# Cross-attention with an FP4 feed-forward on eight cores: w_v's load moved up, a second PSUM bank for the feed-forward of tiles 0 and 1, and rearranged engine programs

### Which function is being tuned?

```python
# x (8, 512, 256), ctx (8, 1024, 256), mask (8, 512, 1024), all f32 but the mask; 16 heads of 16
q, k, v = proj(layernorm(x), w_q, b_q), proj(ctx, w_k, b_k), proj(ctx, w_v, b_v)
p = softmax(where(mask == 0, -1e9, q @ k.T / 4))        # per head, 512 x 1024
x = x + (p @ v) @ w_o.T + b_o
h = fp4_linear(layernorm(x), w_gate), fp4_linear(layernorm(x), w_up)     # 256 -> 704, twice
x = x + fp4_linear(silu(h[0]) * h[1], w_down)           # 704 -> 256

def fp4_quant_dequant(x):      # both operands of every fp4_linear, blocks of 16 along the last axis
    scale = maximum(max(abs(block)) / 6, 1e-12)
    return grid[searchsorted(mid, abs(block / scale))] * sign(block) * scale
```

### What does the change do?

`w_v` is loaded on ScalarE's queue ahead of the second half of `ctx` (two pieces of it). TensorE's first items are rearranged: three more zero products, `v(3)` and the turning of `x` come before the last quarter of `k`. Squares of `k` and `q` can be done by VectorE, and four of them are. The magnitude pass (`_magn`) of weight pieces 2 to 5, of `x` tile 0 and of the first part of `h` tile 0 goes from one ScalarE pass to two VectorE passes. The centring of `x` tiles 2 and 3 goes from VectorE to ScalarE, with the sign turned round. What is left of tiles 0 and 1 after attention takes two banks (6 is `o_ps`, 7 is `bankM`) and no longer only `bankM`. The order of the calls of all three engines changes throughout.

```diff
-              ("tq", 1), ("gu", 1, 0), ("th", 0, 0), ("th", 0, 1), ("dn", 0), ("gu", 1, 1), ("gu", 1, 2), ("th", 1, 0), ("th", 1, 1),
-              ("dn", 1)]
+              ("tq", 1), ("gu", 1, 0), ("th", 0, 1), ("th", 0, 0)]
...
+    TAIL = {("dn", 0): (6, None), ("gu", 1, 1): (7, None), ("gu", 1, 2): (6, ("dn", 0)), ("th", 1, 0): (7, ("gu", 1, 1)),
+            ("th", 1, 1): (6, ("gu", 1, 2)), ("dn", 1): (6, ("th", 1, 1)), ("op", 2): (2, None), ("op", 3): (3, None),
...
+    CENTRED = (2, 3,)
+    BY_VECTOR = {("h", 0, 0), ("w", 2), ("w", 3), ("w", 4), ("w", 5), ("x", 0)}
...
+        def squared(eng, dst, src):
+            if eng is nc.scalar:
+                return nc.scalar.activation(dst, src, ACT.Square)
+            return nc.vector.tensor_tensor(dst, src, src, ALU.mult)
...
-            for u in range(4):
+            def load_ctx(u):
                 load(cT[:, u // 2, 1, 256 * (u % 2):256 * (u % 2) + 256], io["ctx"][u // 2, 1][:, 256 * (u % 2):256 * (u % 2) + 256], ctx_loaded[u][1])
+
+            for u in range(2):
+                load_ctx(u)
             load(wv[:], io["w_v"], wv_loaded)
+            for u in range(2, 4):
+                load_ctx(u)
...
+            def centred_here(t):
+                act.wait_ge(mv2_ready, t + 1)
+                nc.scalar.activation(xq[:, t, :], x2[:, t, :], ACT.Identity, bias=mv2[:, t, 0:1], scale=-1.0).then_inc(centred_by_scalar[t], 1)
...
             gate(1, 0)
...
+            keep_turned(eng, 0, 1)
             keep_turned(eng, 0, 0)
+            centred_here(2)
+            centred_here(3)
             x_magn(2)
+            gate(1, 1)
...
+            def magnitude(name, m, v):
+                behind(name)
+                chained(name, nc.vector.tensor_scalar(m.bitcast(i32), v.bitcast(i32), 0x7F800000, None, ALU.bitwise_and))
+                behind(name)
+                chained(name, nc.vector.tensor_scalar(m, m, 1.0, MAGIC, ALU.max, ALU.mult))
...
             first_k(0, 0)
+            zero_products(3)
             first_k(0, 1)
+            beside("v", 3)
             first_k(1, 0)
+            first_x_turned()
             first_k(1, 1)
-            first_x_turned()
+            first_q(0)
+            first_q(1)
+            beside("nk", 0, 0)
             first_k_norms()
-            beside("v", 3)
-            first_q(1)
-            first_q(0)
-            beside("nk", 0, 0)
...
-            beside("dn", 0)
-            beside("gu", 1, 1)
+            tail("dn", 0)
+            tail("gu", 1, 1)
             tail("tq", 2)
-            beside("gu", 1, 2)
+            tail("gu", 1, 2)
```

More of the change, by code:

```diff
@@ L131, in tail_bank, with bank_of @@
             u = TAIL[use][0]
-            return score[:, u, :] if u < RING else o_ps[:]
+            return score[:, u, :] if u < RING else o_ps[:] if u == RING else bankM[:]
+        def bank_of(use):
+            return tail_bank(use) if use in TAIL else bankM[:]
         x_loaded = [sem(f"x_loaded{u}") for u in range(HF)]
@@ L167, in build @@
             sem(n) for n in ("mv2_ready", "rstd2_ready", "rscale_ready", "x_scaled", "x_magnitude", "xq_ready", "x2_centred", "eps2_added"))
+        centred_by_scalar = {t: sem(f"centred_by_scalar{t}") for t in CENTRED}
         gate_done, h_scaled, h_magnitude, hq_ready = (sem(n) for n in ("gate_done", "h_scaled", "h_magnitude", "hq_ready"))
@@ L275, in biased, with k00_square, k1_square, q0_square @@
             return nc.vector.tensor_scalar(dst, src, bias, None, ALU.add)
+        def squared(eng, dst, src):
+            if eng is nc.scalar:
+                return nc.scalar.activation(dst, src, ACT.Square)
+            return nc.vector.tensor_tensor(dst, src, src, ALU.mult)
+        def k00_square(eng):
+            eng.wait_ge(k_high[0][0], 1)
+            squared(eng, ksq[:, 0, :], th[:, 0, :].bitcast(f32)).then_inc(k_squared[0][0], 1)
+        def k1_square(eng, h):
+            eng.wait_ge(k_high[1][h], 1)
+            if h == 0:
+                filled(eng, ("nk", 0, 0))
+            else:
+                eng.wait_ge(nk01_filled, 1)
+            squared(eng, ksq[:, h, :], th[:, h, :].bitcast(f32)).then_inc(k_squared[1][h], 1)
+        def q0_square(eng, a):
+            eng.wait_ge(q0_high[a], 1)
+            squared(eng, qsq[:, a, :], qh[:, 0, a, :].bitcast(f32)).then_inc(q0_squared[a], 1)
+        def q_square(eng, m, hf):
+            eng.wait_ge(q_high[m, hf], 1)
+            before = {(1, 0): (0, 0), (0, 1): (1, 0), (1, 1): (0, 1)}[m, hf]
+            filled(eng, ("nq",) + before)
+            squared(eng, qsq[:, 0, :], tqh[:].bitcast(f32)).then_inc(q_squared[m, hf], 1)
         def keep_xt0(eng, c):
@@ L547, in gate @@
                 else:
-                    act.wait_ge(beside_filled, max(BI["th", t - 2, 0], BI["th", t - 2, 1]) + 1)
+                    for i in range(2):
+                        filled(act, ("th", t - 2, i))
                     nc.scalar.activation(hg, bank[:, 0:n], ACT.Silu).then_inc(gate_done, 1)
-            k0_high_of(eng, 0)
-            k0_square(1)
+            keep_xt0(eng, 1)
+            keep_xt0(eng, 0)
+            k01_square()
             k0_high_of(eng, 1)
-            keep_xt0(eng, 1)
-            k0_square(0)
+            q0_high_of(eng, 0)
+            q0_square(eng, 0)
             q0_high_of(eng, 1)
-            q0_square(1)
-            q0_high_of(eng, 0)
-            q0_square(0)
+            q0_square(eng, 1)
             exp(0, 0)
@@ L729, in pass_of, with w_magnitude_here, x_magnitude_here, h_magnitude_here @@
                     return nc.vector.scalar_tensor_tensor(v, m, MAGN, v, ALU.max, ALU.subtract)
-                return nc.vector.scalar_tensor_tensor(blocks_of(v), blocks_of(v), -1.0, each(sc), ALU.mult, ALU.mult)
+                return nc.vector.scalar_tensor_tensor(blocks_of(v), blocks_of(v), sign, each(sc), ALU.mult, ALU.mult)
+            def magnitude(name, m, v):
[3 more added lines that the diff above has]
+                chained(name, nc.vector.tensor_scalar(m, m, 1.0, MAGIC, ALU.max, ALU.mult))
+            def w_magnitude_here(k):
+                if k >= 2:
+                    dve.wait_ge(w_taken, k - 1)
+                raw = piece(k)[2]
+                magnitude(("w", k), qm[:, k % 2, 0:raw.shape[1]], raw)
+            def x_magnitude_here(t):
+                magnitude(("x", t), qx[:, t % 2, :], xq[:, t, :])
+            def h_magnitude_here(t, i):
+                lo, hi = parts_of(t)[i]
+                magnitude(("h", t, i), qt[:, t % 2, lo:hi], hid[:, t % 2, lo:hi])
             def weight(k, step):
@@ L735, in weight @@
                     dve.wait_ge(wgu_loaded[k] if k < NWP else wd_loaded[k - NWP], 16)
-                elif step == 4:
-                    dve.wait_ge(w_magnitude, k + 1)
+                elif step == 4 and k in W_SCALAR:
+                    dve.wait_ge(w_magnitude, W_SCALAR.index(k) + 1)
                 elif step == 6:
@@ L745, in weight @@
                 ins = pass_of(step, raw, qm[:, k % 2, 0:raw.shape[1]], wsc[:, b:b + nb], wrs[:, b:b + nb], (1.0 / 6.0, UNTIE))
-                if step == 3:
+                if step == 3 and k in W_SCALAR:
                     ins.then_inc(w_scaled, 1)
@@ L756, in x_round @@
                     dve.wait_ge(rscale_ready, t + 1)
-                if step == 4:
-                    dve.wait_ge(x_magnitude, t + 1)
+                if step == 4 and t in X_SCALAR:
+                    dve.wait_ge(x_magnitude, X_SCALAR.index(t) + 1)
+                elif step == 0 and t in CENTRED:
+                    dve.wait_ge(centred_by_scalar[t], 1)
                 elif step == 0:
-                    dve.wait_ge(x2_centred, t + 1)
+                    dve.wait_ge(x2_centred, [u for u in range(TT) if u not in CENTRED].index(t) + 1)
                 else:
                     behind(("x", t))
-                ins = pass_of(step, xq[:, t, :], qx[:, t % 2, :], qsc[:, t, 0:nb], qrs[:, t, 0:nb], (rscale[:, t, 0:1], rscale[:, t, 1:2]))
-                if step == 3:
+                ins = pass_of(step, xq[:, t, :], qx[:, t % 2, :], qsc[:, t, 0:nb], qrs[:, t, 0:nb], (rscale[:, t, 0:1], rscale[:, t, 1:2]), 1.0 if t in CENTRED else -1.0)
+                if step == 3 and t in X_SCALAR:
                     ins.then_inc(x_scaled, 1)
@@ L777, in h_round @@
                             evacuated(dve, ("gu", t, ch))
-                elif step == 4:
-                    dve.wait_ge(h_magnitude, h_rank(t, i))
+                elif step == 4 and (t, i) in H_SCALAR:
+                    dve.wait_ge(h_magnitude, H_SCALAR.index((t, i)) + 1)
                 else:
@@ L782, in h_round @@
                 ins = pass_of(step, hid[:, t % 2, lo:hi], qt[:, t % 2, lo:hi], qsc[:, t, bs], qrs[:, t, bs], (1.0 / 6.0, UNTIE))
-                if step == 3:
+                if step == 3 and (t, i) in H_SCALAR:
                     ins.then_inc(h_scaled, 1)
@@ L928, in hidden_gate @@
                 dve.wait_ge(gate_done, gate_rank(t, ch))
```

(221 more changed lines are left out.)

201 lines of the change are left out of this document (87 added, 114 removed), and 8 rows, old and new, of the table TAIL.

### Where does the old version spend its time?

One profiled execution on the slowest core, in us unless ns is written; L12 is line 12 of the kernel. 1 busy time (PEld: TensorE's weight loads), 2 busy tenths in 40 slices (PEclk: granted clock), 3 DMA queues, 4 the chain that ended last, 5 costly groups with the idle time before them and its releaser, 6 DMA issues.

```text
span 140.3 us, 3309 instructions; the slowest of 8 cores (137.1 to 140.3 us)
## 1 busy us (share of the span) xinstructions
PE 124.2 (89%) x1281; PEld 71.3 (51%) x1281; DVE 106.6 (76%) x278; ACT 96.5 (69%) x135; POOL 12.0 (9%) x36
## 2 busy tenths in 40 slices
PE   6759999799998998897998899999999869999970
PEld 2346664445654653454653454545457334457750
DVE  2025777598888584468999988989888999999940
ACT  0404717979996999999999999999940227653400
POOL 4021000000373000000002120000001400000000
PEclk9968999999999999999999999999999999999996
DMA  4795979965446023143600000000000100000021
GB/s 134 143 278 178 164 258 301 313 213 136 117 99 262 2 56 74 25 113 83 257 5 0 5 0 0 5 0 7 0 0 0 40 0 0 0 5 2 0 82 44
DMA packets 7539, 11.93 MB, mean 85 GB/s; under 512 B 1120, under 2 KB 4448, under 8 KB 7520
## 3 DMA queue, kind: packets, MB, share of 16 engines
q1 hardware_dynamic: 6656, 10.62, 26.9%
q10 hardware_dynamic: 864, 1.05, 2.7%
HBM read 7.47 MB, written 0.52 MB: 57 GB/s over the span
## 4 chain that ended last, share of the span: by engine, by line
PE 45%; ACT 13%; DVE 12%; DMA 11%; SPq 10%; issue 5%; POOL 2%; DVEq 0%; ACTq 0%; POOLq 0%
PE score L1314 18%; PE o_ps L1314 13%; PE bankM L1314 12%; ACT prob L517 12%; DMA xres<-x 10%; SPq L355 4%; SPq L346 3%; SPq L337 2%; DMA ql<-tql 1%; DVE stat L793 1%; PE score L1352 1%; ACT mask_in L522 1%; DVE tql L828 1%; DVE tqh L275 1%; DVE xq L725 1%
## 5 line engine op out<-in xcount | busy, mean ns | idle before, releaser
L517 ACT ACTIVATE prob<-score,bsh 128x1024 f32<-128x1024 f32 x64 | 67.1, 1127 | 6.1 <-DVE bsh L857 3.8
L1314 PE MATMUL o_ps<-prob,v_aug 128*17 128x256 f32 x512 | 32.9, 381 | 1.4 <-ACT prob L517 1.4
L1314 PE MATMUL score<-qh,kS 32*128 32x256 f32 x256 | 20.1, 328 | 1.5 <-ACT prob L517 1.1
L1314 PEld LDWEIGHTS score<-qh,kS 32*128 32x128 f32 x256 | 12.3, 182 | 14.6 <-ACT prob L517 10.9
L1314 PEld LDWEIGHTS o_ps<-prob,v_aug 128*17 128x17 f32 x512 | 12.7, 97 | 13.5 <-ACT prob L517 2.7
L1314 PE MATMUL score<-ql,kS 32*128 32x256 f32 x256 | 16.7, 275 | 0.0
L1314 PEld LDWEIGHTS score<-ql,kS 32*128 32x128 f32 x256 | 12.5, 184 | 0.0
L1314 PE MATMUL bankM<-wguT,xqT 128*128 128x512 f32 (+1 forms) x24 | 11.1, 583 | 0.9 <-DVE xq L945 0.6
L1314 PE MATMUL score<-wguT,xqT 128*128 128x512 f32 (+1 forms) x20 | 8.8, 571 | 0.0
L793 DVE BATCH_NORM_STATS2 stat<-xres 128x6 f32<-128x256 f32 x4 | 1.5, 417 | 8.2 <-DMA xres<-x 8.2
L1314 PE MATMUL score<-cT,wk 128*128 128x256 f32 x16 | 5.4, 495 | 2.5 <-DMA cT<-ctx 2.5
(11 more groups left out here) (167 smaller groups left out, 220.5 us busy)
## 6 DMA issues: line engine op xcount, KB each, us to landing
mask_in<-mask SPq DMA_DIRECT2D x4, 512.0 KB, 4.4
wgu_raw<-w_gate_up SPq DMA_DIRECT2D x4, 352.0 KB, 5.6
kS<-th SPq DMA_DIRECT2D x8, 128.0 KB, 3.1
kS<-tl SPq DMA_DIRECT2D x8, 128.0 KB, 3.7
wd_raw<-w_down SPq DMA_DIRECT2D x2, 384.0 KB, 9.0
qh<-tqh SPq DMA_DIRECT2D x12, 64.0 KB, 2.2
ql<-tql SPq DMA_DIRECT2D x12, 64.0 KB, 2.1
wq<-w_q SPq DMA_DIRECT2D x2, 257.0 KB, 6.6
```

What stands on the lines that cost most here:

```text
L517: nc.scalar.activation(prob[:, t % NPROB, 2 * p:2 * p + 2, :], score[:, u:u + 2, :], ACT.Exp, scale=SCALE, bias=bsh[:, hf, m, 2 * a + p:2 ...
L1314: return nc.tensor.matmul(out, lhsT, rhs, start=start, stop=stop, skip_group_check=shared)
```

### How long did it take before?

| what | value |
|---|---|
| time, median of three | 143.03 us |
| profiled execution, its own time | 142.01 us |
| its span on the slowest core (8 cores: 137.1 to 140.3) | 140.3 us |
| busy: PE, PEld, DVE, ACT, POOL | 124.2, 71.3, 106.6, 96.5, 12.0 us |
| 64 exps (L517) | 67.1 us, 1,127 ns each |
| granted TensorE clock on that core | 0.98 of full speed |

### What was predicted before the run?

Limits taken: waits for shifts and x's turning at the start, ScalarE then TensorE in attention, VectorE behind it. Gains 0.8 + 1.0 + 0.7 = 2.5 us gave 140.5 us; with new waits 141.0 us, range 138.8 to 143.4.

### Did it help?

New time over old: 0.974, so faster.

The changed kernel takes 139.09 us (median of four runs, 138.05 to 139.79) against 142.81 us for the kernel before in the same comparison: ratio 0.974, 95% interval 0.968 to 0.980. The profiled execution took 138.68 us, its span on the slowest core is 136.9 us (8 cores: 135.2 to 136.9). All medians, ratios and intervals are of executions in which no die ran slowed, and a ratio can differ by up to 0.4% from the quotient of two medians.

What follows compares the result with a forecast made beforehand.

Steps and rivals of the forecast that it cites:

- new waits: Whole kernel: new fixed orders bring some new waits, moving the likeliest time from 140.5 to 141.0 us.
- from 60 to 80 us ScalarE has no gap: Attention: over 4 us less ScalarE work, but only TensorE's 2.1 us idle can be won; 1.0 us counted.
- VectorE pays up to 7.8 us: Mostly early: eight VectorE passes of 704 to 768 columns, priced by 0.34 us for 256 columns.
- The way named for the other side: Attention: added VectorE passes make bankM items late and stop TensorE; 2 us lost, about 143.8 us; slower given 0.13.
- the start gains 0.8 us: Start: turning x before k's last quarter saves q's branch about 1 us, less some for later ctx; 0.8 us gained.
- behind attention VectorE is the limit: Behind attention: VectorE gives up two centrings and a copy pair, 1.25 us; 0.7 us won after a handover wait.
- The word on the bank: Behind attention: second bank lets tile 1's gate and up products start before readout, but VectorE remains the limit.

### Why was the prediction wrong?

The forecast was 141.0 us, 1.4% faster, with a range of 138.8 to 143.4. The kernel took 139.09 us and is 2.6% faster (139.09 against 142.81 us, ratio 0.974, 0.968 to 0.980). The direction was right and the time lies in the range; the size of the gain was forecast at about half. That the total came into the range is in part luck, as its terms missed both ways: 0.8 us gained at the start, 1.0 in attention and 0.7 behind it were forecast, less 0.5 for new waits; measured in the median core were 0.8 lost, 2.5 won and 1.15 won.

**The main cause.** In the median core attention became 2.5 us shorter (82.0 to 79.5 us), because TensorE, with the same 76.5 us of work, idles 3.0 us in it and not 5.4. This takes both parts of the change together, the magnitude passes moved from ScalarE to VectorE and the new order of all engines:

| order | passes by | time | attention, median core | without the exps' wait behind the load of x |
|---|---|---|---|---|
| old | ScalarE | 1.000 | 82.0 us | 81.0 us |
| old | nobody (left out for four weight pieces) | 0.999 | 81.2 us | 80.4 us |
| old | VectorE | 1.016 | 84.3 us | 83.0 us |
| new | ScalarE | 0.989 | 81.5 us | 81.5 us |
| new | VectorE | 0.974 | 79.5 us | 79.5 us |

The last column takes out one wait. In the old order VectorE waits for the load of x's second half while the bank that TensorE needs next is not yet emptied, and an exp then waits for its scores: 0.6 to 2.0 us in seven of eight cores before the change, up to 3.5 us in other kernels of that order. In the new order the bank is emptied first, and in 32 core records this wait is seen once, with 0.4 us. This explains about 1 us of the 2.5; it is read from the traces, and no run moves this item alone. The rest of the gain, 1.5 us, comes with the passes: in the new order attention is 2.0 us longer when ScalarE does them, and then, that wait aside, half a microsecond longer than in the old order.

**Step: from 60 to 80 us ScalarE has no gap, so taking over 4 us of passes and squares from it wins about 1.0 us of TensorE's idle time.** This step failed, in both directions. In the old order a relieved ScalarE wins nothing in the time: with the four weight passes left out on every engine the kernel took 142.27 us (ratio 0.999), and the last two stretches of attention took 20.29 and 17.99 us in the median core against 20.28 and 18.00. ScalarE at 20.00 of 20 us looked like the limit and was not alone in it: the two passes that fall into these stretches stand where TensorE has no gap either (busy 6.86 of 6.86 us around the first of them), and 1.7 of its 2.1 us of idle time there lie ahead of them. In the new order the six passes are worth 1.5% of the time: put back on ScalarE, the kernel took 141.42 us and attention 2.0 us more, and behind two of the passes TensorE waited 0.95 and 0.90 us for an exp. The sum held one term for the relief and none for the order; worse, it took half a microsecond off for "new waits" that a new order would bring. What the passes are worth depends on the order, so the two can't be summed.

**Step: VectorE pays up to 7.8 us for the two passes of four weight pieces, mostly where it has room.** The price was too high: a pass of 704 columns took 0.52 and 0.53 us, one of 768 columns 0.54 and 0.56, so eight took 4.3 us. The error was to scale 0.34 us for 256 columns in proportion; the same kind of pass takes 0.29 us at 256 and 0.52 at 704, so that 448 more columns cost 0.23 us. The rounding passes, with two tensors read, take 0.42 us at 256 columns and 0.88 us at 704, 0.46 us for the same 448. The Trainium skill, in "VectorE: DVE Perf Modes", section "What auto-detection actually checks", has the engine take its two-port mode where a single source and the destination lie in SBUF, and its table of tiers, in the section "The perf-mode tier table", has f32 `tensor_scalar` at 2x. By that rule a one-source pass costs about half per column, and the trace agrees.

**The way named for the other side: VectorE's added passes make what TensorE waits for late, 143.8 us.** This mechanism exists and was priced too low. In the old order it made the kernel 1.6% slower (145.32 us), and attention 2.0 us longer beside the wait behind the load of x. What kept it out of the changed kernel is the new order. The chance given to it rested on VectorE's share of busy time, which was 90% in both orders in that stretch or above, and says nothing of whether the passes stand ahead of something urgent. The Trainium skill, in "Perfetto Trace Analysis", section "Optimizing Scalar/DVE Operations", expects an operation that either engine can do to be faster on VectorE where it has a fast mode there, and suggests giving work to ScalarE when VectorE is saturated. Here VectorE was busy 18.0 of 20 us from 60 to 80 us where the move lost, and 19.1 of 20 us where it won: its busy share did not decide it.

**Step: the start gains 0.8 us, as x is turned ahead of k's last quarter.** It gained nothing. x was turned at 12.96 us in the slowest core, no sooner than before (12.91), and in the median core 1.3 us later (12.5 against 11.2), because TensorE's list has `v(3)` ahead of it, which waits for `w_v`: 1.65 us in one core. The 21.87 us from which the step started were those of the slowest core, whose loads had come late; in the median core the first exp began at 20.1 us before and 0.8 us later after the change. With the old start put back the kernel took 139.59 us, ratio 0.973 against 0.974. That doesn't show the delay to be free, as the first exp began at 20.9 us in the median core of that run too. Over all profiled executions the old start lets the cores spread more (first exp 19.7 to 23.3 us over 40 core records, against 20.3 to 22.9 over 24), and the time is that of the slowest core; whether this cancels the delay was not tested.

**Step: behind attention VectorE is the limit and gives up 1.25 us, of which 0.7 are won; the bank matters little.** The size was near, 1.15 us measured, and VectorE gave up 1.7 us (30.2 to 28.5 us of work). With the second bank alone, in the old order, that part stayed at 32.64 us: there the bank was not the limit, as was said. TensorE was as full as VectorE, though, 30.0 us before and 30.1 after, and with 1.4 us of idle time left it is the fuller engine now. The word on the bank was wrong for the new order. With a single bank that part takes 33.50 us and the whole kernel 142.03 us, ratio 0.995, so that most of the gain is gone although attention stays at 79.5 us. Undone in the new order, the bank costs 2.9 us of the time and the passes 2.3, so neither alone is the gain. VectorE's smaller load did not help without the bank, and the bank did not help in the old order; whether it takes VectorE's smaller load or the order of its items was not tested.

In the median core the span is 2.7 us shorter (138.7 to 136.0): 2.5 and 1.15 us won, 0.8 lost at the start, and about 0.2 behind the last addition. The profiled execution of the kernel before was a quick one, 142.01 us against a median of 142.81; over all executions on record the median core gained 3.4 us (139.35 to 135.9), near the 3.7 us of the time.

Not tried: the squares that moved to VectorE, and ScalarE's centring, each by itself, and the old order with nothing moved but the copy that empties the bank, to ahead of the statistics of x.

### What carries over to other kernels?

Where two engines are both near full in a stretch, relieving one of them can be worth nothing as long as the fixed order of the other gives it no gap to fill (0.1% in the old order here, 1.5% in the new one); forecast a transfer of work and the new order that goes with it as one term, and look for its bound in the idle time of the engine with the constant work (here 5.4 us in attention, of which 2.3 were won). A full engine in a window of 20 us is no proof that it sets the pace: see whether the engine with the constant work has a gap behind the very items that would go, and leave them out in one run. Work that is moved must be placed with regard to what stands behind it in the list of the engine that receives it, and so must an item that waits for a load.

### What did the runs show that I had not expected?

- Leaving out four ScalarE passes of 0.8 us each from attention, two of them in its last two stretches, changed these by at most 0.01 us in the median core, although ScalarE had been busy 37.2 of 38.3 us in them.
- The part behind attention is the same to 0.02 us in all eight cores of the kernel before (32.63 to 32.65 us), while the time from the first exp to the end of attention differs by 2.3 us between cores (80.9 to 83.1) with the same program; with the passes moved in the old order it differs by 4.2 us (82.7 to 86.9). Most of this is the exps' wait behind the load of x: without it the cores lie within 0.7 and 0.9 us.
- Changing little more than who owned one bank cost 2.0 us behind attention in one order and 0.0 in the other.
